# A mixture of experts computed for the two picked experts of each token alone, behind an attention block, on one core

## The chip, the cores and the metric

One Trainium2 chip, one of its cores. The time is that of one execution on the device, in microseconds (us). PE is the engine that multiplies matrices, DVE and ACT are the elementwise engines, POOL is GpSimd, SP issues transfers. A letter q behind an engine's name means its queue of instructions that aren't counted as busy (PEq, SPq).

## The reference

The input is 16 batches of 128 tokens with 128 features. The first half is a gated cross attention, the second half a gated mixture of experts with a shared expert:

```python
x = x + tanh(g_xattn) * attention(layernorm(x), ctx)          # 16 heads of 8
xf = layernorm(x)                                             # 2048 tokens x 128
scores = softmax(xf @ gate_w.T)                               # 8 experts
_, idx = top_k(scores + gate_b, 2)
expert = lambda i: silu((xf @ w1[i] + b1[i]) * (xf @ w3[i] + b3[i])) @ w2[i] + b2[i]   # hidden width 176
x = x + tanh(g_ffn) * (sum over the two picked: scores[i] * expert(i)  +  shared expert)
```

The reference computes all 8 experts for each token and weights six of them with zero. Everything is float32.

## The kernel before

The first half goes through `for j in range(FIRST_STEP, LAST_STEP + 1)`, twelve steps (j = -4 to 7), each engine with its own hand-written order of the work of five or six batch pairs at different stages: pair j + 4 is normalised, pair j + 3 projected, batch 2j + 2 scored, 2j exponentiated, pair j - 2 projected out, pair j - 3 normalised for the second half and routed. The scores are stacked by transfers from SP (`fill_stack`, `fill_max_rows`). Every wait is a semaphore with a written count, and each engine carries its list out in order.

The second half is dense. The hidden rows of the 8 experts and the shared one stand behind each other, 9 times 176 = 1584 rows, in TILES = 13 tiles of 128 rows, for CHUNKS = 4 chunks of 512 tokens: 52 tiles. To keep float32's accuracy in the fast number format each factor is cut into a high and a low part, and each product is done in three matmuls of 512 columns (L1211 to L1213 for both halves of the first layer, L1223, L1224 and L1229 for the second). One tile takes `copy_z3` (ACT, L693), `gate` (DVE, L949), `silu` (ACT, L700), `weigh` (DVE, L965, multiplies with the token's weight for that expert), `cut_hi` (ACT, L705) and `cut_hidden` (POOL, L530, subtracts the high part to get the low one, the last two tiles on DVE). `layer2(n - LAG)` runs four tiles behind `layer1(n)`. The tokens' weights come from `route` on DVE (23 small operations for each of three groups of batches), are turned by PE, stored to DRAM and read back by SP as broadcast rows (`fill_rows`, L404). The end of the attention (batch 15, the pairs 5 to 7 of the second norm and of the routing) is laid between the first tiles by `behind_attention`.

At the end of each chunk `copy_y`, `turn_y`, `finish` add the result to x1, and SP stores 256 KB (L413).

Of the kernel before, what the change touches and what calls it, by code (L numbers as in the profile page):

```python
# [8 lines left out]
I32 = mybir.dt.int32  # L9
ALU = mybir.AluOpType  # L10
# [26 lines left out]
WSLICE = TILES * P // PAIRS  # L37
SHARED_TILE = E * HID // P
assert SHARED_TILE * P == E * HID and SHARED_TILE == TILES - 2
REST = ROWS - (TILES - 1) * P  # L40
REST3 = 64
WEIGHT_RING = 4
Z_RING = 3
HID_SLOTS = 2
HID_RING = 5
LAG = 4
LATE_TILES = 2
# [4 lines left out]
ROUTED = slice(0, 4), slice(4, 8), slice(8, 16)  # L52
ROUTE_STEPS = 23

WEIGHTS_AT = {step: (2 * (step - 4), 2 * (step - 4) + 1) for step in range(4, 8)}


def build(nc, xc, mk, wqkvo, cols, rows, gate_w, ident, experts, expert_cols, out):
# [3 lines left out]
    routing = nc.dram_tensor("routing_scratch", (E, B * P), F32, kind="Internal").ap()  # L62

    with ExitStack() as ctx:  # L64
# [13 lines left out]
        z1_bank = [score_banks[:, 0, :], score_banks[:, 1, :], qk_bank[:, :]]  # L78
        z3_bank = [in_bank[:, :], prob_banks[:, 0, :], prob_banks[:, 1, :]]
        y_bank, yt_bank = value_bank, out_bank  # L80
# [7 lines left out]
        we_in = sb("we_in", [P, 2, 3, WSLICE])  # L88
        we_hi = sb("we_hi", [P, 3, TILES * P], F32R)
        we_lo = sb("we_lo", [P, 3, TILES * P], F32R)  # L90
        ecols_sb = sb("ecols_sb", [P, 3, TILES])
        rest_b3 = sb("rest_b3", [P, TILES])
# [3 lines left out]
        unused = sb("unused", [P, 1])  # L96

# [31 lines left out]
        xn2 = sb("xn2", [P, 2, D])  # L129
        xn2_t = sb("xn2_t", [P, 2 * P])  # L130
        x_hi = sb("x_hi", [P, B * P], F32R)
        x_lo = sb("x_lo", [P, B * P], F32R)
# [7 lines left out]
        r_pick = sb("r_pick", [P, B, E])  # L140
        r_sel = sb("r_sel", [P, 2, B, E])
        weight = sb("weight", [P, B, E])
        weight_rest = sb("weight_rest", [P, B, E])
        weight_parts = sb("weight_parts", [P, B, PARTS, E], BF16)
        weight_t = sb("weight_t", [E, CHUNK])
        weight_rows = sb("weight_rows", [P, WEIGHT_RING, CHUNK])
        last_rows = sb("last_rows", [P, CHUNK])


        z3 = stack[:, 0].rearrange("p w i t -> p (w i t)").bitcast(F32).rearrange("p (k t) -> p k t", t=CHUNK)  # L150
        z = stack[:, 2].rearrange("p w i t -> p (w i t)").bitcast(F32).rearrange("p (k t) -> p k t", t=CHUNK)
        hid = xin[:].rearrange("p k i c -> p k (i c)")
        act = sb("act", [P, Z_RING, CHUNK])
        act_last = sb("act_last", [P, CHUNK])
        hid_hi = sb("hid_hi", [P, HID_RING, CHUNK], F32R)
        hid_lo = sb("hid_lo", [P, HID_RING, CHUNK], F32R)
        y_t = sb("y_t", [P, CHUNK])
# [9 lines left out]
        s_bo = sem("s_bo")  # L167
        s_ones = sem("s_ones")
        s_rest = sem("s_rest")
        s_experts = sems("s_experts", 2)  # L170
        s_whi = sem("s_whi")
        s_wlo = sem("s_wlo")
# [48 lines left out]
        s_xhi = sem("s_xhi")  # L221
        s_xlo = sem("s_xlo")
        s_logit = sem("s_logit")
        s_logit_sb = sem("s_logit_sb")
        s_route = sem("s_route")
        s_route_exp = sem("s_route_exp")

        s_weight_t = sem("s_weight_t")
        s_weight_sb = sem("s_weight_sb")
        s_weight_dram = sem("s_weight_dram")  # L230
        s_rows = sems("s_rows", WEIGHT_RING)
        s_last_rows = sem("s_last_rows")
        s_z1 = sem("s_z1")
        s_z3 = sem("s_z3")
        s_z3_sb = sem("s_z3_sb")
        s_z = sem("s_z")
        s_act = sem("s_act")
        s_hid = sem("s_hid")
# [29 lines left out]
        def tile_of(n):  # L268
            return divmod(n, TILES)
# [1066 lines left out]
```

## Time and profile before

| | us |
|---|---|
| median of 3 runs (lowest, highest) | 290.06 (288.99, 294.22) |
| the profiled execution's own time | 288.95 |
| its span, first to last instruction | 286.9 |
| busy: PE, DVE, ACT, POOL | 230.7, 189.3, 167.7, 144.5 |

The span is what the profile divides into stretches; the 2.05 us between it and the execution's own time lie outside the instructions. Busy times are sums over the span, so they say little of a single stretch: the first 141 us are attention, the rest is the expert stretch. All transfers of this kernel are issued by SP and ACT; POOL issues none.

### The profile page before, as it was taken

Reading aid. Unit: us, or ns where it says so; the run is one execution under the profiler, and the core shown is the slowest. Engines: PE = TensorE matmul, PEld = TensorE weight load, DVE = VectorE, ACT = ScalarE, POOL = GpSimd, SP = SyncE. Lnnn points to the kernel's source line nnn. Section 1 sums busy time; section 2 is a strip of 40 time slices with the busy share of each in tenths; the row PEclk is TensorE's granted clock in tenths of the full one; section 3 lists DMA queues with packets and bytes.
Section 4 is the critical chain, followed back from the end, with each engine's and each line's share of the span. In section 5 each row is a group of like instructions: output and inputs, shape, how many; then the busy total and the mean of one; then the engine's idle time right before and its main releaser. Section 6 shows DMA issues by size and latency. Waiting matters only on the chain. (4 is left out here: it accounts for less than half of the span.)

```text
span 286.9 us, 5834 instructions
## 1 busy us (share of the span) xinstructions
PE 230.7 (80%) x2024; PEld 160.3 (56%) x2024; DVE 189.3 (66%) x388; ACT 167.7 (58%) x317; POOL 144.5 (50%) x177
## 2 busy tenths in 40 slices
PE   1705699978999896996687696987989989999973
PEld 0402345545566563564465474755867868888851
DVE  2773656768788885675326544459986878689973
ACT  2300235645557664466536464597778878888771
POOL 6836231424446264316323848346446776776760
PEclk9999858999999998697579988899999999999999
DMA  7477857686685857113402312111343145303401
GB/s 228 117 131 153 159 136 138 160 175 119 151 155 163 175 119 106 44 46 107 92 2 75 104 45 101 48 38 54 107 141 119 55 126 165 129 34 125 139 0 37
DMA packets 28237, 30.96 MB, mean 108 GB/s; under 512 B 4208, under 2 KB 20848, under 8 KB 28208
## 3 DMA queue, kind: packets, MB, share of 16 engines
q1 hardware_dynamic: 27712, 30.19, 42.8%
q10 hardware_dynamic: 496, 0.40, 0.5%
q8 instruction: 16, 0.26, 0.4%
q14 instruction: 13, 0.11, 0.1%
HBM read 25.07 MB, written 4.26 MB: 102 GB/s over the span
## 5 line engine op out<-in xcount | busy, mean ns | idle before, releaser
L530 POOL TENSOR_TENSOR hid_lo<-xin,hid_hi 128x512 fp32r<-128x512 f32 x50 | 72.9, 1462 | 51.2 <-ACT hid_hi L705 51.1
L792 DVE TENSOR_REDUCE neg_max<-score_banks 128x8 f32<-128x1024 f32 x32 | 39.0, 1219 | 18.4 <-PE score_banks L1041 18.4
L965 DVE SCALAR_TENSOR_TENSOR xin<-act,ecols_sb,weight_rows 128x512 f32<-128x512 f32 x44 | 43.4, 986 | 7.6 <-ACT act L700 3.7
L582 ACT ACTIVATE probs<-prob_banks 128x1024 f32<-128x1024 f32 x32 | 32.5, 1014 | 22.1 <-PE prob_banks L1041 22.0
L949 DVE SCALAR_TENSOR_TENSOR stack<-score_banks,ecols_sb,stack 128x512 f32<-128x512 f32 (+1 forms) x35 | 26.1, 747 | 24.9 <-PE score_banks L1213 17.3
L705 ACT ACTIVATE hid_hi<-xin 128x512 fp32r<-128x512 f32 x52 | 32.5, 624 | 8.9 <-DVE xin L965 8.9
L1058 PE MATMUL score_banks<-stack 48*128 48x128 bf16 x256 | 14.4, 240 | 21.9 <-issue 9.7
L700 ACT ACTIVATE act<-stack 128x512 f32<-128x512 f32 x48 | 30.0, 626 | 1.9 <-ACT weight_t L624 1.2
L693 ACT ACTIVATE stack<-prob_banks,ecols_sb 128x512 f32<-128x512 f32 x32 | 21.8, 682 | 14.9 <-PE prob_banks L1213 14.8
L1223 PE MATMUL bank<-hid_hi,we_hi 128*128 128x512 f32 x52 | 21.9, 421 | 4.1 <-ACT y_t L710 2.7
L1058 PEld LDWEIGHTS score_banks<-stack 48*128 48x128 bf16 x256 | 8.2, 102 | 29.4 <-issue 13.0
L1229 PE MATMUL bank<-hid_lo,we_hi 128*128 128x512 f32 x52 | 21.4, 411 | 2.1 <-POOL hid_lo L530 1.6
L1224 PE MATMUL bank<-hid_hi,we_lo 128*128 128x512 f32 x52 | 20.7, 399 | 0.0
L1080 PE MATMUL bank<-probs,v_one 128*32 128x128 f32 x512 | 19.5, 299 | 0.2 <-issue 0.2
L480 POOL TENSOR_TENSOR x_lo<-xn_t,x_hi 128x256 fp32r<-128x256 f32 x8 | 5.9, 734 | 27.0 <-ACT x_hi L604 27.0
L454 POOL TENSOR_TENSOR qk_parts<-qk_rest,qk_parts 128x512 bf16<-128x512 f32 x7 | 8.2, 1169 | 20.8 <-DVE qk_parts L781 20.8
L949 DVE SCALAR_TENSOR_TENSOR stack<-bank,ecols_sb,stack 128x512 f32<-128x512 f32 (+1 forms) x17 | 12.7, 746 | 7.9 <-ACT stack L693 6.6
L1080 PEld LDWEIGHTS bank<-probs,v_one 128*32 128x32 f32 x512 | 14.6, 119 | 2.6 <-issue 1.4
L1211 PE MATMUL bank<-x_hi,we_hi 128*128 128x512 f32 x32 | 13.3, 417 | 2.7 <-issue 2.7
L1068 PE MATMUL prob_banks<-stack 51*128 51x128 bf16 x256 | 13.8, 232 | 1.8 <-DMA stack<-max_t 1.8
L693 ACT ACTIVATE stack<-bank,ecols_sb 128x512 f32<-128x512 f32 x16 | 10.9, 679 | 7.5 <-PE bank L1213 7.5
L1041 PE MATMUL score_banks<-mask_swap,ident_bf 64*64 64x512 bf16 x64 | 14.6, 454 | 0.0
(143 smaller groups left out, 553.6 us busy)
## 6 DMA issues: line engine op xcount, KB each, us to landing
weight_rows<-routing_scratch SPq DMA_DIRECT2D x16, 256.0 KB, 3.2
stack<-parts_scratch SPq DMA_DIRECT2D x16, 192.0 KB
parts_scratch<-qk_parts SPq DMA_DIRECT2D x7, 384.0 KB, 4.0
we_in<-experts SPq DMA_DIRECT2D x7, 312.0 KB, 4.1
xin<-xc SPq DMA_DIRECT2D x8, 256.0 KB, 4.0
mask_in<-mk SPq DMA_DIRECT2D x8, 256.0 KB, 4.0
stack<-parts_scratch SPq DMA_DIRECT2D x16, 128.0 KB
weight_rows<-routing_scratch SPq DMA_DIRECT2D x8, 224.0 KB, 3.1
```

The source lines that it names most:

```text
L530: pool.tensor_tensor(hid_lo[:, n % HID_RING], hid[:, n % HID_SLOTS], hid_hi[:, n % HID_RING], ALU.subtract).then_inc(s_hid_lo, 1)
L582: act_e.activation(probs[:, n % PROB_RING], prob_banks[:, :, :], ACT.Exp, scale=QSCALE)\
L693: act_e.activation(z3[:, k], z3_bank[k], ACT.Identity, bias=ecols_sb[:, 1, m:m + 1])\
L700: act_e.activation(act_of(n)[0:k], z[0:k, n % Z_RING], ACT.Silu).then_inc(s_act, 1)
L705: act_e.activation(hid_hi[:, n % HID_RING], hid[:, n % HID_SLOTS], ACT.Copy).then_inc(s_hid_hi, 1)
L792: dve.tensor_reduce(neg_max[:, b % 2, :, 0, G * h:G * h + G], score_banks[:, :, :].rearrange("p g (h k) -> p g h k", h=G), AX.X, ALU.max, ...
L949: dve.scalar_tensor_tensor(z[0:i, k], z1_bank[k][0:i], ecols_sb[0:i, 0, m:m + 1], z3[0:i, k], ALU.add, ALU.mult).then_inc(s_z, 1)
L965: dve.scalar_tensor_tensor(hid[:, k], act_of(n), ecols_sb[:, 2, m:m + 1], rows_m, ALU.add, ALU.mult).then_inc(s_hid, 1)
L1058: pe.matmul(score_banks[:, g, n * P:(n + 1) * P], side(b, g, QROWS, 0, G * h + n), side(b, g, QROWS, 1, G * h + n), start=n == 0, stop=Fal ...
L1080: mm = pe.matmul(value_bank[32 * n:32 * n + 32, h * P:(h + 1) * P], v_one[:, b // 2 % STACK_RING, b % 2, at:at + 32], probs[:, (2 * b + h) ...
L1223: pe.matmul(y_bank[:, :], we_hi[:, 2, cols_m], hid_hi[:, k], start=m == 0, stop=False)
L1229: pe.matmul(y_bank[:, :], we_hi[:, 2, cols_m], hid_lo[:, k], start=False, stop=m == TILES - 1)\
```

## The change

The attention stays, except that PE projects and turns the last pairs through other banks (`tail_bank`) and that the norm of pairs 6 and 7 is written by DVE. The dense expert stretch is replaced.

- **Routing.** Five groups of batches (4, 4, 4, 2, 2) instead of three. DVE picks the two experts with its max and max-index operations (12 + 2 per batch steps a group). PE counts, with small products against a triangle and ones (`rank`, `count_all`), at which place of its expert's list each token stands. DVE turns it into a row number (`slot`).
- **Sending.** `send` writes, per batch and pick, 128 normalised token rows of 130 numbers (520 bytes: row, token number, weight) to the DRAM array `x_rows` by an indirect transfer issued by POOL: 32 of them.
- **Tables.** `tables` computes on DVE, in 15 dependent operations, from the counts of the experts which rows each of the ROUTED_TILES = 39 tiles of 128 places reads and which expert it belongs to.
- **Tiles.** An item u is a tile of 128 tokens: 16 of the shared expert (first layers before the loop) and 39 routed ones, tile r being item 16 + r. `fetch(r)` reads 128 rows by an indirect transfer; PE turns them (`turn_x`), multiplies with the expert's w1 and w3 in one plain float32 product of 352 columns, whose weights' address comes from a register (`load_expert`); ACT copies the w3 half, DVE multiplies, ACT takes the silu, PE turns and multiplies with w2, ACT weights the result (`weigh`), and `give_back(r)` writes 128 rows of 512 bytes to `y_rows` by a further indirect transfer. All 39 are carried out whether full or not; rows without a token fetch a dummy row, and their results are dropped.
- **End.** When all rows are back, SP reads `y_rows` (2 MB) in eight transfers, DVE adds both picks and the residual, SP stores.

The hidden biases go through DRAM once in three bfloat16 parts and enter each tile by one product of 352 columns. The weights are loaded once in plain float32; the cutting into high and low parts is gone everywhere in the second half.

Cut to its core:

```diff
-LAG = 4
-LATE_TILES = 2
...
+SLOTS = P
+ROUTED_TILES = (2 * B * P) // SLOTS + E - 1
+TOKENS = B * P
+DUMMY = E * TOKENS
+ROW = D + 2
+NO_TOKEN = 1 << 20
+X_RING = 8
+AHEAD = 5
+XT_RING = 2
+XTS_RING = 3
+Z_RING = 2
+HT_RING = 2
+HTS_RING = 3
+ACT_RING = 4
+Y_RING = 2
+YS_RING = 4
...
-ROUTED = slice(0, 4), slice(4, 8), slice(8, 16)
...
+ROUTED = slice(0, 4), slice(4, 8), slice(8, 12), slice(12, 14), slice(14, 16)
...
+    x_rows = nc.dram_tensor("x_rows", (DUMMY + 1, ROW), I32, kind="Internal").ap()
+
+    y_rows = nc.dram_tensor("y_rows", (2 * TOKENS, D), F32, kind="Internal").ap()
...
+                if j in (6, 7):
+                    for e in range(5) if j == 6 else range(5, E + 1):
+                        load_w2(e)
...
+            for k in range(YS_RING):
+                sp.wait_ge(s_y_row[k], 16 * len(range(k, ROUTED_TILES, YS_RING)))
+            for c in range(B // 4):
+                for pick in range(2):
+                    load_results(c, pick)
+            for c in range(B // 4):
+                store_result(c)
+            sp.wait_ge(s_out, 16 * (B // 4))
...
+            def send(group, picks=(0, 1)):
+                n = ROUTED[group]
+                if group == 0:
+                    pool.wait_ge(s_ids, 1)
+                pool.wait_ge(s_twin, n.stop // 2)
+                pool.wait_ge(s_route[group], route_steps(group))
+                for pick in picks:
+                    for b in range(n.start, n.stop):
+                        pool.indirect_dma_start(x_rows[:, :], bass.IndirectOffsetOnAxis(slot[:, pick, b:b + 1], 0),
+                                                xrow[:].bitcast(I32)[:, pick, b, :], None).then_inc(s_sent, 16)
...
+                if j == 7:
+                    send(0)
+
+            scale2(5)
+            normalise2(5)
+            scale2(6)
+            send(1, (0,))
+            scale2(7)
+            send(1, (1,))
+            for group in range(2, GROUPS):
+                send(group)
...
+            def fetch(r):
+                k = r % X_RING
+                if r == 0:
+                    pool.wait_ge(s_table, 2)
+                    pool.wait_ge(s_none_dram, 16)
+                    pool.wait_ge(s_sent, 16 * 2 * B)
+                if r >= X_RING:
+
+                    pool.wait_ge(s_xt, r - X_RING + 1)
+                    pool.wait_ge(s_y_sb, r - X_RING + 1)
+                    pool.wait_ge(s_y_row[(r - X_RING) % YS_RING], 16 * ((r - X_RING) // YS_RING + 1))
+                pool.indirect_dma_start(x_in[:].bitcast(I32)[:, k, :], None, x_rows[:, :],
+                                        bass.IndirectOffsetOnAxis(tile_rows[:, r:r + 1], 0)).then_inc(s_x_in[k], 16)
+
+            def give_back(r):
+                pool.wait_ge(s_y_sb, r + 1)
+                pool.indirect_dma_start(y_rows[:, :],
+                                        bass.IndirectOffsetOnAxis(x_in[:].bitcast(I32)[:, r % X_RING, D:D + 1], 0),
+                                        y_out[:, r % YS_RING, :], None, bounds_check=2 * TOKENS - 1, oob_is_err=False)\
+                    .then_inc(s_y_row[r % YS_RING], 16)
+
+            for r in range(AHEAD):
+                fetch(r)
+            for r in range(ROUTED_TILES):
+                if r + AHEAD < ROUTED_TILES:
+                    fetch(r + AHEAD)
+                give_back(r)
...
+            def copy_z3(u):
+                act_e.wait_ge(s_z, u + 1)
+                need(act_e, s_gate, u - Z_RING + 1)
+                act_e.activation(z3[:, u % Z_RING], z_bank[u % Z_RING][:, HID:H13], ACT.Copy).then_inc(s_z3_sb, 1)
...
+            def silu(u):
+                if u == 0:
+                    act_e.wait_ge(s_hid_ones, 2)
+                act_e.wait_ge(s_gate, u + 1)
+                need(act_e, s_ht, u - ACT_RING + 1)
+                src = shared_z[:, u] if shared(u) else gate_z[:, u % ACT_RING]
+                act_e.activation(hid[:, u % ACT_RING, 0:HID], src, ACT.Silu).then_inc(s_act, 1)
+
+            def weigh(r):
+                act_e.wait_ge(s_y, B + r + 1)
+                if r >= YS_RING:
+                    act_e.wait_ge(s_y_row[r % YS_RING], 16 * (r // YS_RING))
+                act_e.activation(y_out[:, r % YS_RING], y_bank[(B + r) % Y_RING], ACT.Copy,
+                                 scale=x_in[:, r % X_RING, D + 1:D + 2]).then_inc(s_y_sb, 1)
+
+            silu(0)
+            for v in range(ITEMS + 2):
+                if 0 <= v - B + 2 < ROUTED_TILES:
+                    copy_z3(v + 2)
+                if v + 1 < ITEMS:
+                    silu(v + 1)
+                if 0 <= v - B - 2:
+                    weigh(v - B - 2)
...
+            def gate(u):
+                dve.wait_ge(s_z3_sb, u + 1)
+                need(dve, s_act, u - ACT_RING + 1 if not shared(u) else 0)
+                k = u % Z_RING
+                to = shared_z[:, u] if shared(u) else gate_z[:, u % ACT_RING]
+                dve.tensor_tensor(to, z_bank[k][:, 0:HID], z3[:, k], ALU.mult).then_inc(s_gate, 1)
...
+            def copy_x_t(r):
+                dve.wait_ge(s_xt, r + 1)
+                need(dve, s_z, B + r - XTS_RING + 1)
+                dve.tensor_copy(x_t[:, r % XTS_RING], xt_bank[r % XT_RING]).then_inc(s_xt_sb, 1)
+
+            def copy_hid_t(u):
+                dve.wait_ge(s_ht, u + 1)
+                need(dve, s_y, u - HTS_RING + 1)
+                dve.tensor_copy(hid_t[:, u % HTS_RING], ht_bank[u % HT_RING]).then_inc(s_ht_sb, 1)
+
+            def add_shared(u):
+                dve.wait_ge(s_y, u + 1)
+                dve.scalar_tensor_tensor(x1[:, u, :], y_bank[u % Y_RING], tanh_g[:, 1:2], x1[:, u, :],
+                                         ALU.mult, ALU.add).then_inc(s_shared, 1)
+
+            for v in range(ITEMS + 2):
+                if 0 <= v - B + 3 < ROUTED_TILES:
+                    copy_x_t(v - B + 3)
+                if 0 <= v - B + 2 < ROUTED_TILES:
+                    gate(v + 2)
+                if v < ITEMS:
+                    copy_hid_t(v)
+                if 0 <= v - 2 < B:
+                    add_shared(v - 2)
+
+            def add_results(c):
+                rows_c = x1[:, 4 * c:4 * c + 4, :]
+                dve.wait_ge(s_y_in[c], 32)
+                dve.tensor_tensor(y_in[:, 0, 4 * c:4 * c + 4, :], y_in[:, 0, 4 * c:4 * c + 4, :],
+                                  y_in[:, 1, 4 * c:4 * c + 4, :], ALU.add).then_inc(s_sum, 1)
+                dve.wait_ge(s_shared, 4 * c + 4)
+                dve.wait_ge(s_sum, c + 1)
+                dve.tensor_tensor(rows_c, rows_c, y_in[:, 0, 4 * c:4 * c + 4, :], ALU.add).then_inc(s_result, 1)
+
+            for c in range(B // 4):
+                add_results(c)
...
+            def layer1(u, expert=None):
+                k = u % Z_RING
+                if u == 0:
+                    pe.wait_ge(s_bias, 32)
+                    pe.wait_ge(s_w13_shared, 32)
+                    pe.wait_ge(s_max, 2 * B)
+                if shared(u):
+                    pe.wait_ge(s_xn2_t_sb, u // 2 + 1)
+                    x, w, b = xn2_t[:, u * P:(u + 1) * P], w13_sb[:, E * H13:], b13_sb[:, E * H13:]
+                else:
+                    if u == B:
+                        pe.wait_ge(s_w13, 64)
+                    pe.wait_ge(s_xt_sb, u - B + 1)
+                    x = x_t[:, (u - B) % XTS_RING]
+                    w, b = w13_sb[:, bass.ds(expert * H13, H13)], b13_sb[:, bass.ds(expert * H13, H13)]
+                need(pe, s_gate, u - Z_RING + 1)
+                pe.matmul(z_bank[k], ones_bf[:], b, start=True, stop=False)
+                pe.matmul(z_bank[k], x, w, start=False, stop=True).then_inc(s_z, 1)
+
+            def turn_x(r):
+                pe.wait_ge(s_x_in[r % X_RING], 16 * (r // X_RING + 1))
+                need(pe, s_xt_sb, r - XT_RING + 1)
+                pe.transpose(xt_bank[r % XT_RING], x_in[:, r % X_RING, 0:D], ident_sb[:]).then_inc(s_xt, 1)
+
+            def turn_hid(u):
+                pe.wait_ge(s_act, u + 1)
+                if u == 0:
+                    pe.wait_ge(s_exp, 2 * B)
+                    pe.wait_ge(s_attn, B)
+                need(pe, s_ht_sb, u - HT_RING + 1)
+                for i in range(2):
+                    t = pe.transpose(ht_bank[u % HT_RING][:, i * P:(i + 1) * P], hid[:, u % ACT_RING, i * P:(i + 1) * P],
+                                     ident_sb[:])
+                t.then_inc(s_ht, 1)
+
+            def layer2(u, expert=E):
+                pe.wait_ge(s_ht_sb, u + 1)
+                if u == 0:
+                    pe.wait_ge(s_w2, N_W2)
+                    pe.wait_ge(s_logit_sb, PAIRS)
+                used = u - Y_RING + 1
+                need(pe, s_shared, min(used, B))
+                need(pe, s_y_sb, used - B)
+                for i in range(2):
+                    w = w2_sb[:, i, E * D:] if shared(u) else w2_sb[:, i, bass.ds(expert * D, D)]
+                    mm = pe.matmul(y_bank[u % Y_RING], hid_t[:, u % HTS_RING, i * P:(i + 1) * P], w,
+                                   start=i == 0, stop=i == 1)
+                mm.then_inc(s_y, 1)
...
+            rank(3)
+            layer1(8)
+            rank(4)
+            count_all()
+            for u in range(9, B):
+                layer1(u)
...
+            def load_expert(r):
+                if r == 0:
+                    pe.wait_ge(s_table, 2)
+                experts_of[r] = pe.value_load(tile_expert[0:1, r:r + 1], min_val=0, max_val=E - 1)
+
+            for v in range(ITEMS + 1):
+                if 0 <= v - B + 3 < ROUTED_TILES:
+                    load_expert(v - B + 3)
+                    turn_x(v - B + 3)
+                if 0 <= v - B + 2 < ROUTED_TILES:
+                    layer1(v + 2, experts_of[v - B + 2])
+                if v < ITEMS:
+                    turn_hid(v)
+                if 1 <= v:
+                    layer2(v - 1, experts_of.get(v - 1 - B))
```

## Rows read from the trace of the kernel before

**Rows 1.** The page: span, PE's busy time, the 40 slices of its clock and of DMA.
```profile
span 286.9 us, 5834 instructions
...
PE 230.7 (80%) x2024; PEld 160.3 (56%) x2024; DVE 189.3 (66%) x388; ACT 167.7 (58%) x317; POOL 144.5 (50%) x177
...
PEclk9999858999999998697579988899999999999999
...
GB/s 228 117 131 153 159 136 138 160 175 119 151 155 163 175 119 106 44 46 107 92 2 75 104 45 101 48 38 54 107 141 119 55 126 165 129 34 125 139 0 37
```

**Rows 2.** Stretches: us, PE, PEld, DVE, ACT, POOL busy (xinstructions), granted clock, DMA share, GB/s.
```profile
0.00:141.00 141.00, 106.72 (x1454) 65.27 (x1454) 93.04 (x243) 65.41 (x137) 60.22 (x108) 0.91 0.63 136
141.00:287.00 146.00, 124.02 (x570) 95.01 (x570) 96.25 (x145) 102.29 (x181) 84.29 (x70) 0.96 0.26 81
...
180.00:280.00 100.00, 92.72 (x414) 72.36 (x412) 77.71 (x112) 80.56 (x139) 62.54 (x43) 0.99 0.28 91
```

**Rows 3.** The chain that ended last, in the expert stretch: start us, us, what.
```profile
241.77 1.53 POOL hid_lo L530
243.31 0.52 issue
...
243.86 1.54 POOL hid_lo L530
```

**Rows 4.** Timeline at the end of the attention loop: start, us, instruction [idle before].
```profile
140.44 0.29 DVE L812 TENSOR_TENSOR attn<-bank,recip 128x128 f32<-128x128 f32 x1 [0.24 <-PE bank L1105]
```

**Rows 5.** The same for PE.
```profile
143.03 0.77 PE L1211 MATMUL bank<-x_hi,we_hi 128*128 128x512 f32 x1 [2.70 <-issue]
...
145.86 1.57 PE L1080 MATMUL bank<-probs,v_one 128*32 128x128 f32 x32
```

**Rows 6.** POOL's groups by form: busy us, mean ns of one, idle before.
```profile
L530 POOL TENSOR_TENSOR hid_lo<-xin,hid_hi 128x512 fp32r<-128x512 f32 x50 | 72.9, 1462 | 51.2 <-ACT hid_hi L705 51.1
...
L442 POOL TENSOR_SCALAR xn<-xin,nmean,rstd 128x128 f32<-128x128 f32 x16 | 7.1, 449 | 0.9
```

**Rows 7.** The instructions of line L530: min/median/max ns, first to last start.
```profile
L530 POOL TENSOR_TENSOR hid_lo<-xin,hid_hi x50: 1282/1372/1783, 154.8 to 277.7; 128x512 fp32r<-128x512 f32 x50
```

**Rows 8.** Timeline of SP's queue: start, us that the issues took.
```profile
129.94 0.41 SPq L363 DMA_DIRECT2D we_in<-experts  x1
...
131.38 1.50 SPq L351 DMA_DIRECT2D stack<-max_t  x2
```

**Rows 9.** DMA issues of the page: KB each, median us from issue to landing.
```profile
weight_rows<-routing_scratch SPq DMA_DIRECT2D x16, 256.0 KB, 3.2
```

**Rows 10.** A smaller one, from the fuller list of DMA issues.
```profile
weight_rows<-routing_scratch SPq DMA_DIRECT2D x8, 64.0 KB, 2.3
```

**Rows 11.** Timeline of PE, an fp32 product of 256 columns (two records) at 28 us.
```profile
28.92 1.06 PE L1025 MATMUL bank<-xn_t,w_sb 128*128 128x256 f32 x2
```

**Rows 12.** The same product at 67 us.
```profile
67.09 0.59 PE L1025 MATMUL bank<-xn_t,w_sb 128*128 128x256 f32 x2
```

**Rows 13.** Timeline of PE behind a pause.
```profile
177.76 0.66 PE L1119 MATMUL bank<-ident_sb,xn 128*128 128x128 f32 x2 [2.70 <-issue]
...
178.64 0.63 PE L1224 MATMUL bank<-hid_hi,we_lo 128*128 128x512 f32 x1
```

**Rows 14.** ACT's and DVE's groups by form: busy us, mean ns of one, idle before.
```profile
L600 ACT ACTIVATE xn_t<-bank 128x256 f32<-128x256 f32 x8 | 3.0, 379 | 0.8 <-PE bank L1119 0.8
...
L568 ACT ACTIVATE v_one<-bank 128x128 f32<-128x128 f32 x16 | 3.5, 277 | 3.9 <-PE bank L1031 3.8
...
L864 DVE TENSOR_TENSOR r_pick<-r_bias,r_max 128x32 f32<-128x32 f32 x4 | 0.8, 191 | 0.1
```

**Rows 15.** Timeline of the last microseconds, DVE and SP's queue.
```profile
283.48 0.69 DVE L976 TENSOR_TENSOR x<-bank,x 128x512 f32<-128x512 f32 x1 [2.09 <-PE bank L1235]
284.20 0.39 SPq L413 DMA_DIRECT2D out<-x  x1
```

More of the change, by code:

```diff
@@ L266, in batch_exists, with shared, w2_pieces, route_steps @@
             return 0 <= b < B
-        def tile_of(n):
-            return divmod(n, TILES)
-        def routed(n):
-            c, m = tile_of(n)
-            return SHARED_TILE * c + m
-        def spans(m):
-            for expert in range(m * P // HID, -(-(m + 1) * P // HID)):
-                yield expert, max(expert * HID - m * P, 0), min((expert + 1) * HID - m * P, P)
-        def row_dmas(n):
-            r = routed(n)
-            return sum(len(list(spans(t % SHARED_TILE))) for t in range(r % WEIGHT_RING, r + 1, WEIGHT_RING))
+        def shared(u):
+            return u < B
+        ITEMS = B + ROUTED_TILES
+        def w2_pieces(e):
+            for i, rows_n in ((0, P), (1, REST_ROWS)):
+                turn = min(P - (e * HID + i * P) % P, rows_n)
+                for first, to in (0, turn), (turn, rows_n):
+                    if first < to:
+                        yield i, first, to
+        N_W2 = 16 * (1 + sum(len(list(w2_pieces(e))) for e in range(E + 1)))
+        def route_steps(group):
+            return 12 + 2 * (ROUTED[group].stop - ROUTED[group].start)
+        def picked(group):
+            return route_steps(group) - 4
+        def tail_bank(k):
+            return (in_bank if k == 6 else prob_banks[:, 0] if k == 7 else out_bank)[:, 0:2 * P]
         def stored(k):
             return 16 * (k // 2 + 1) + (16 if k % 2 == 0 else 0)
-        def act_of(n):
-            return act_last[:] if n % TILES == TILES - 1 else act[:, n % Z_RING]
         def qk_of(k, w):
@@ new lines, in _ @@
+            copy_values(15)
+            copy_z3(2)
+            copy_xn2_t(5)
+            copy_z3(3)
+            copy_logits(5)
+            twin_rows(5)
+            copy_xn2_t(6)
+            copy_z3(4)
+            copy_attn_t(7)
+            copy_logits(6)
+            copy_z3(5)
+            twin_rows(6)
+            route_exp(2)
+            copy_z3(6)
+            route_exp(3)
+            copy_xn2_t(7)
+            copy_z3(7)
+            copy_logits(7)
+            route_exp(4)
+            copy_z3(8)
@@ L841, in route @@
-                for k in range(first, last + 1):
+                    return t[:, n].rearrange("p (n c) -> p n c", c=1).broadcast_to([P, batches_n, E])
+                for k in range(first, min(last, route_steps(group) - 1) + 1):
                     if k == 0:
@@ new lines, in _ @@
+            gate(9)
+            route(4, 14, 15)
+            tables()
+            for u in range(10, B):
+                gate(u)
+            def copy_x_t(r):
[6 more added lines that the diff above has]
+                dve.tensor_copy(hid_t[:, u % HTS_RING], ht_bank[u % HT_RING]).then_inc(s_ht_sb, 1)
@@ L1280, in _ @@
-            pe.wait_ge(s_result, CHUNKS - 1)
-            turn_y(CHUNKS - 1)
+            weigh_values(15)
+            project_out(6)
+            rank(1)
+            layer1(2)
+            turn_values(15)
+            turn_xn2(5)
+            layer1(3)
+            route(5)
+            turn_xn2(6)
+            layer1(4)
+            turn_attn(7)
+            route(6)
+            layer1(5)
+            project_out(7)
+            rank(2)
+            layer1(6)
+            turn_xn2(7)
+            layer1(7)
```

786 lines of the change are left out of this document (360 added, 426 removed).

## The prediction

> **What bounds the kernel now.** I read the page's busy times first: PE is busy for 230.7 of 286.9 us [rows 1]. Then the stretches: 141.0 us of attention, and 146.0 us of experts in which PE is busy for 124.0 us (85%), from 180 to 280 us for 92.7 of 100, at a granted clock of 0.99 [rows 2]. So the expert stretch is a dense one: 52 tiles in 146 us are 2.8 us each. The chain that ended last runs there from one POOL cut to the next with short gaps, 1.53 us of cut and a turn of 2.1 us (241.77 to 243.86) [rows 3]; PE and POOL are near each other. What a new stretch must beat is 146 us, counted from the end of the attention loop at 141 us, where DVE's division of batch 14 ends (140.44 plus 0.29) and PE goes on at 143.03 [rows 4, 5].
>
> **The sum is made along the order of the lists.** The new program has less arithmetic: 39 + 16 tiles of 128 tokens, each one product of 352 columns and small ones. I therefore looked in the four lists for who waits for whom, and found one ring of waits that goes round once per routed tile. POOL carries out fetch(r + 5), give_back(r), fetch(r + 6), give_back(r + 1), and so on. give_back(r) waits for weigh(r). ACT's list has weigh(r) behind copy_z3 of tile r + 4 (in turn v = r + 18 it is copy_z3(v + 2), silu(v + 1), weigh(v - 18)). That copy waits for layer1 of tile r + 4, and PE's list has this behind turn_x(r + 5) (in the same turn v: turn_x(v - 13), then layer1(v + 2)). turn_x(r + 5) waits for fetch(r + 5) to land, and that was issued behind give_back(r - 1). So each fetch is issued only after the fetch before it has landed and been worked on. Five tiles of lead don't help: the lead is used up by the five turns between a tile's turn_x and its weigh. The ring is: landing, turn_x, layer1, copy_z3, silu, weigh, give_back's issue, the next fetch's issue, landing. Nothing in it lies beside anything else in it.
>
> **A lap of the ring.**
> - PE. An fp32 product of 256 columns takes 1.06 us at 28 us and 0.59 us at 67 us [rows 11, 12]: these are the two levels, 1.2 and 2.4 GHz. Behind a pause of 2.70 us PE runs the next 512-column products at 0.63 us each from 177.76 on [rows 13]; in the ring PE pauses for some 4 us in each lap, so I take the lower level. 352 columns are then 1.06 + 96 x (0.85 / 256) = 1.4 us (at the higher 0.75), the bias product of 352 single-pass columns 0.3 (0.15), turn_x 0.3 (0.15; two turned blocks take 0.66 [rows 13]). Sum 2.0 us, at the higher level 1.05. Reading the register goes before turn_x and lies beside the landing.
> - ACT. A copy of 256 columns takes 0.379, one of 128 0.277 us [rows 14]; copy_z3 and silu (176) 0.31 each, weigh (128) 0.28: 0.9 us.
> - The two issues on POOL. The trace has no transfer issued by POOL. From below: SP spends 0.41 us on an issue, and 0.75 on one with many short rows [rows 8]. From above: POOL's own operations, 0.45 us for 128 x 128 and 1.46 for 128 x 512 [rows 6]. A list of 128 row addresses lies between; I take 1.0 us, the ends are 0.4 and 1.5. Two of them: 2.0 (0.8 to 3.0).
> - Landing. 64 KB from DRAM land 2.3 us after the start of SP's issue [rows 10]; less the issue of 0.4 that is 1.9 us (1.6 to 2.8; 256 KB take 3.2 [rows 9]).
> - Hops and extra waits between four engines: 0.3 us (0.1 to 0.5).
>
> Together 2.0 + 0.9 + 2.0 + 1.9 + 0.3 = 7.1 us, with the ends 4.5 (1.05 + 0.9 + 0.8 + 1.6 + 0.1) and 9.2. What PE has left of a turn (turning the hidden rows, layer2, some 1.5 to 2 us) is hidden in the 4 us in which it waits; if that cover went, the ring would still set the pace.
>
> The Trainium skill prices a part of this (DMA: Bandwidth & Descriptors, Latency and other measured facts): the first byte of a transfer comes after about 600 ns where hardware makes the descriptors and after about 1 us where software does. By that page a fetch would land 0.4 us later than SP's 2.3, at 2.7 against my 2.9; the lap would be 6.9 and the total some 7 us less.
>
> **Before the ring.** Attention loop: unchanged at 141. The dropped cuts (eight of ACT and eight of POOL) were off the chain, the extra issues of weights on SP (27 or so at 0.45) are partly before the last transfers of the scores: 0 +- 3 us. Then three things run side by side.
> - The last pair to its logits: 1.57 us of weighing values [rows 5], 0.7 of projecting, then eleven small steps of 0.3 to 0.8 us and seven shared first layers of some 1 us on PE between them: 141 + 17 = 158.
> - DVE's routing: about 50 operations, their starts 0.22 us apart (0.19 each [rows 14]), = 11, with the tables 15 x 0.3 = 4.5, with the waits on PE's ranks 2.5: 158 + 18 = 176.
> - POOL: 24 sends behind the loop (the first 8 lie in its last step) at 1.0 us, with some 10 us of waits: 176 also.
> PE's first layers 12 to 15 wait in the two z banks for gates that stand behind the tables: four at 1.4 us, 182. ACT's silu table 1.3, and 13 turns of shared items before the first turn_x, at 1.1 us (two turns, two short products, two copies): 198. Five more turns with a whole routed tile's work in them at 2.5 us: turn_x(5) at 210. Ends: 195 and 230 (the sends at 1.5 us make POOL the late one, at 188 plus the landing, of which the shared turns hide most).
>
> **The ring** turns for the fetches 6 to 38: 33 x 7.1 = 234 us, to 444.
>
> **Behind it.** Four and a half turns without fetches 8.5, weigh 0.3, give_back 1.0, its landing 2.0. Then 2 MB are read: the busiest slices move 160 to 228 GB/s [rows 1], I take 180: 11.6 us. The last two additions of 512 columns 1.4 (0.69 each [rows 15]), the store and the end 2.7 (284.20 to 286.9 [rows 15, 1]). Sum 27.5: span 472. With the 2.05 us that lie outside the span before, 474 us, against 288.95 of the profiled execution, which is 1.1 us under the median of the runs. So +185 us, and 474 stands for the median too.
>
> **Rivals.**
> - A: the clock doesn't fall. PE works in each lap, and two thirds of this trace's slices are at the full level [rows 1]. Against it stands the row behind a pause of 2.7 us [rows 13]. The lap is 0.95 shorter: 474 - 31 = 443.
> - B: the issues are dear or disturbed, 1.5 us and more. The cut of L530 takes 1.28 us at the least and 1.78 at the most [rows 7], 0.5 more where DVE works beside it. At 1.5 each, a lap is 8.1, 33 us more, and the sends give 8: 515. The Trainium skill has the mechanism (SBUF — State Buffer, Who interferes with whom): descriptors written by GpSimd wait while DVE holds the shared pair of ports, as in its copies in the fast mode. In the ring DVE's copies lie before weigh and mostly not beside the issues; so the row's 0.5 is the upper end by the page as well.
> - C: the ring is not closed, as some wait comes earlier than I read it, and each tile costs what the busiest engine needs: POOL 2 x 1.0, PE at the full level 1.8 plus the register read, 2.5 us. Then 198 + 39 x 2.5 + 27 = 323 + 2 = 325. For it: the written lead of five. Against: the lists, which are carried out in order.
> - D, the other side: with the ring open and the issues at the SP queue's 0.41 us, PE alone sets the pace at the full clock, 1.8 us a tile, and the cheap sends let the first routed tile start at 175. Then 175 + 39 x 1.8 + 27 + 2 = 274, faster. It decides from a turn below (289 - 2 - 27 - 175) / 39 = 2.2 us on, or 1.6 if the start is 198. Against it: one landing alone, 1.9 us, is more than that, and the ring has one in each turn.
> - E, the change doesn't do what it says, as most of the 39 tiles are empty: 4096 picks fill at least 32 of them, and empty ones are carried out as well. No time changes; no chance of its own.
>
> **How the numbers follow.** Forecast 0.55, A 0.14, B 0.20, C 0.08, D 0.03. The terms' ends for the forecast alone give 195 + 33 x 5.8 + 27 + 2 = 415 (issues at 0.6 each, landing at 1.6) to 230 + 33 x 8.4 + 30 = 537; A and B lie inside. I reach down to 395 for A with cheap issues and up to 545 for B with a late start; C and D, 0.11, stay outside with some 0.05 above. A change of more than about 2% is what a measurement of this kernel can tell: faster by that 0.02, within it 0.01, slower 0.97.
>
> **What would show it.** In the profile of the changed kernel POOL's indirect issues of the routed stretch should come in pairs, give_back and fetch back to back, some 1 us each, then a gap of about 5 us; turn_x should wait for the transfer into x_in in nearly every turn, and from the seventh routed tile on the distance of two turn_x should be about 7 us with a clock of about 0.5. ACT's weigh should follow copy_z3 and silu at once. turn_x(5) should stand near 210 us. The prediction is wrong if turn_x doesn't wait for the transfers, if the distance is under 4 us, or if POOL is busy throughout the stretch (then its issues, not the ring, are the bound). A start of the routed tiles far from 198 would be a miss of a size, not of the mechanism.

## The result, and the profile after

The new kernel takes 486.9 us (median of 4 runs, 485.5 to 488.8) against 289.5 for the kernel before: 1.687 times as long, with a 95% interval of 1.674 to 1.701 (one of the kernel before's four executions, 294.2 us, was in a slower state and is left out of the ratio). The forecast was 474.0 in a range of 395 to 545. The profiled execution has a span of 485.5 us where 472 was forecast.

The page of the kernel after, its counterparts to [rows 1] and [rows 6]. The fourth line shown is the chain that ended last, by line: the landing of the fetched rows in x_in has the largest share of it.

```profile
span 485.5 us, 6630 instructions
...
PE 261.6 (54%) x2114; PEld 176.6 (36%) x2114; DVE 163.6 (34%) x507; ACT 107.4 (22%) x294; POOL 168.1 (35%) x241
...
PEclk9756999999958568985557556575575655756575
...
DMA x_in<-x_rows,tile_rows 18%; PE score_banks L1355 11%; POOL y_rows L661 7%; DMA stack<-parts_scratch 3%; PE score_banks L1354 3%; ACT hid L829 2%; ACT y_out L835 2%; PE bank L1383 2%; PE prob_banks L1360 2%; PE bank L1360 2%; SPq L424 2%
...
L661 POOL DMA_INDIRECT y_rows<-y_out,x_in x39 | 39.2, 1006 | 196.3 <-ACT y_out L835 195.1
...
L1360 PE MATMUL prob_banks<-ident_sb,x_in 128*128 128x128 f32 x20 | 8.9, 447 | 76.8 <-DMA x_in<-x_rows,tile_rows 76.6
...
L1360 PE MATMUL bank<-ident_sb,x_in 128*128 128x128 f32 x19 | 8.5, 449 | 71.7 <-DMA x_in<-x_rows,tile_rows 71.3
```

No engine is busy for more than 54% of the span, where PE had 80% before. L1360 is `turn_x` (its two banks make two groups). PE waited 76.6 + 71.3 = 147.9 us in front of it for the transfer into x_in; POOL waited 195.1 us in front of `give_back` (L661) for ACT's `weigh` (L835). These two waits are each other's cause, which the chain shows.

The stretches, columns as in [rows 2]:

```profile
141.00:206.00 65.00, 45.26 (x300) 32.42 (x298) 35.41 (x152) 17.87 (x55) 33.28 (x39) 0.77 0.10 32
...
240.00:440.00 200.00, 83.36 (x260) 59.45 (x260) 25.05 (x78) 21.12 (x78) 52.26 (x53) 0.59 0.07 17
```

In 200 us of routed tiles PE is busy for 42% at a granted clock of 0.59, a mean of times at the full level of 2.4 GHz and times at the lower of 1.2; before, it was 93% at 0.99 [rows 2]. The chain of waits through one lap there:

```profile
299.00 1.01 POOL y_rows L661
300.00 0.30 issue
300.31 2.54 DMA x_in<-x_rows,tile_rows
...
302.89 0.47 PE prob_banks L1360
303.37 0.29 PE score_banks L1354
303.66 1.19 PE score_banks L1355 x2
...
305.08 0.34 ACT hid L829
305.42 0.27 ACT y_out L835
...
305.72 0.03 POOLq L661
305.75 0.53 issue
306.28 0.04 POOLq L655
306.32 0.17 issue
306.49 1.01 POOL y_rows L661
```

This is the forecast's ring: give_back, fetch, landing, turn_x, the bias product (L1354) and layer1 (L1355), copy_z3 (from 304.87), silu (hid), weigh (y_out), give_back. From one give_back to the next it is 306.49 - 299.00 = 7.49 us. `turn_x(0)` starts at 197.49, `turn_x(5)` at 205.79, `turn_x(38)` at 458.34; between the last two lie 33 laps of 7.65 us on average, 7.465 in the median of all distances.

A few laps are longer, the last three of all (8.44 to 8.48) most plainly. The chain at the fetch of tile 37, and below it the timeline of the last microseconds:

```profile
446.31 3.50 DMA x_in<-x_rows,tile_rows
```
```profile
469.18 0.98 POOL L661 DMA_INDIRECT y_rows<-y_out,x_in  x1 [0.30 <-issue]
471.41 5.25 SPq L479 DMA_DIRECT2D stack<-y_rows  x8
475.28 0.69 DVE L1164 TENSOR_TENSOR stack<-stack 128x512 f32<-128x512 f32 x1 [10.31 <-DMA stack<-y_rows]
...
482.06 0.69 DVE L1168 TENSOR_TENSOR x<-x,stack 128x512 f32<-128x512 f32 x1
```

The landing took 3.50 us in place of 2.54. The three laps end on tiles 36 to 38, in which all 128 places are empty, so that all read the one dummy row: with the reference's inputs the eight experts' lists fill 36 tiles, and the five other laps of 7.95 us and more end on tiles 16, 19, 22, 27 and 29, which hold 30 to 53 tokens. From the last `turn_x` on the rest of the tiles, the last give_back (469.18), the reads of y_rows by SP and DVE's additions follow each other. The end needs 485.5 - 458.34 = 27.2 us.

### The profile page after: what moved, and what is told of

Its sections match the earlier page's. It is cut to its first block, busy times and chain, and to the rows that moved or that the text cites. A ratio compares the mean times of both kernels' runs of the same rounds, so it can differ in the third digit from the quotient of the medians.

```text
span 485.5 us, 6630 instructions
## 1 busy us (share of the span) xinstructions
PE 261.6 (54%) x2114; PEld 176.6 (36%) x2114; DVE 163.6 (34%) x507; ACT 107.4 (22%) x294; POOL 168.1 (35%) x241
## 4 chain that ended last, share of the span: by engine, by line
PE 32%; DMA 26%; issue 14%; POOL 9%; DVE 6%; ACT 6%; SPq 5%; POOLq 1%; ACTq 0%; DVEq 0%
DMA x_in<-x_rows,tile_rows 18%; PE score_banks L1355 11%; POOL y_rows L661 7%; DMA stack<-parts_scratch 3%; PE score_banks L1354 3%; ACT hid L829 2%; ACT y_out L835 2%; PE bank L1383 2%; PE prob_banks L1360 2%; PE bank L1360 2%; SPq L424 2%; PE bank L1246 2%; PE score_banks L1224 2%; PE score_banks L1207 2%; DVE neg_max L893 2%
## 5 line engine op out<-in xcount | busy, mean ns | idle before, releaser
L661 POOL DMA_INDIRECT y_rows<-y_out,x_in x39 | 39.2, 1006 | 196.3 <-ACT y_out L835 195.1
L727 ACT ACTIVATE z<-score_banks 128x176 f32<-128x176 f32 x55 | 17.3, 317 | 264.4 <-PE score_banks L1355 264.4
L1383 PE MATMUL bank<-w_sb,hid_t 128*128 (+1 forms) x220 | 49.7, 369 | 1.4 <-DVE x L1148 1.0
L1360 PE MATMUL prob_banks<-ident_sb,x_in 128*128 128x128 f32 x20 | 8.9, 447 | 76.8 <-DMA x_in<-x_rows,tile_rows 76.6
L1355 PE MATMUL score_banks<-w_sb,x_t 128*128 x78 | 50.2, 744 | 0.0
L1360 PE MATMUL bank<-ident_sb,x_in 128*128 128x128 f32 x19 | 8.5, 449 | 71.7 <-DMA x_in<-x_rows,tile_rows 71.3
L1383 PEld LDWEIGHTS bank<-w_sb,hid_t 128*128 128x128 f32 x220 | 44.6, 282 | 3.3 <-DVE hid_t L1144 2.5
L656 POOL DMA_INDIRECT x_in<-x_rows,tile_rows x39 | 37.8, 969 | 13.7 <-issue 11.6
L553 POOL DMA_INDIRECT x_rows<-xrow,slot x32 | 31.6, 988 | 14.0 <-issue 8.1
L1360 PEld LDWEIGHTS prob_banks<-ident_sb,x_in 128*128 128x128 f32 x20 | 3.5, 176 | 81.7 <-DMA x_in<-x_rows,tile_rows 81.3
L944 DVE TENSOR_TENSOR gate_z<-score_banks,z 128x176 f32<-128x176 f32 x39 | 13.3, 341 | 55.3 <-ACT z L727 55.3
L1360 PEld LDWEIGHTS bank<-ident_sb,x_in 128*128 128x128 f32 x19 | 3.4, 177 | 76.7 <-DMA x_in<-x_rows,tile_rows 75.9
L1354 PE MATMUL score_banks<-b_sb,ones_bf 128*128 (+1 forms) x55 | 24.9, 452 | 3.2 <-DVE shared_z L944 3.2
L1355 PEld LDWEIGHTS score_banks<-w_sb,x_t 128*128 128x128 f32 x78 | 21.3, 296 | 0.7
```

The lines of the kernel that those rows point to most:

```text
L553: pool.indirect_dma_start(x_rows[:, :], bass.IndirectOffsetOnAxis(slot[:, pick, b:b + 1], 0), xrow[:].bitcast(I32)[:, pick, b, :], None).t ...
L656: pool.indirect_dma_start(x_in[:].bitcast(I32)[:, k, :], None, x_rows[:, :], bass.IndirectOffsetOnAxis(tile_rows[:, r:r + 1], 0)).then_inc ...
L661: pool.indirect_dma_start(y_rows[:, :], bass.IndirectOffsetOnAxis(x_in[:].bitcast(I32)[:, r % X_RING, D:D + 1], 0), y_out[:, r % YS_RING, ...
L727: act_e.activation(z3[:, u % Z_RING], z_bank[u % Z_RING][:, HID:H13], ACT.Copy).then_inc(s_z3_sb, 1)
L1354: pe.matmul(z_bank[k], ones_bf[:], b, start=True, stop=False)
L1355: pe.matmul(z_bank[k], x, w, start=False, stop=True).then_inc(s_z, 1)
```

## The experiments

The theory is the ring, as forecast. Its rivals: POOL's issues themselves set the pace, the clock does, or the lead in the buffers does without a ring. "Distance" is that between the starts of two `turn_x`; its median is taken over all 38. A time is one run where no range stands with it. The kernel before, run beside them, had medians of 288.2, 292.5 and 289.3 us in the three series; the kernel after was not run again there, and `turn_x(0)` lies anywhere between 195.4 and 202.3 us in these runs. So small differences are read from the distances in the traces, and not from the totals.

**1. A ring of buffers for 16 tiles instead of 8, the lead as it was.**

```diff
-X_RING = 8
+X_RING = 16
```

> Sixteen places for fetched tiles (X_RING = 16) with the lead of five unchanged. Ring of waits: nothing changes, as the lead and not the places closes the ring: two turn_x remain 7.4 to 8.5 us apart, total 485 to 489 us. Rival 'the places': if fetch waits for a place (for the landing of the rows of three tiles before) the lap shortens, by the 0.3 to 2 us of that wait, total 420 to 475.

Measured: 491.5 us, above the 485 to 489 expected, and a distance of 7.43 (before the edit 7.465). The buffers don't bound. The 4.6 us more lie ahead of the ring: `turn_x(0)` starts 4.5 us later, at 202.03, and the first send already stands at 130.2 instead of 125.7, in the attention, whose code is unchanged. Its cause stays open: the clock was 0.91 instead of 1.00 there from 60 to 100 us, but with a lead of 7 `turn_x(0)` came at 202.25 with a clock of 1.00 in the same stretch.

**2, 3, 4. The same buffers with a lead of 6, 7 and 10.**

```diff
-AHEAD = 5
+AHEAD = 6
```

(7 and 10 in the other two.) By the lists a lead of 5 lets one tile into each lap, 6 lets in two, 7 three.

> Sixteen places and a lead of six. Ring of waits: fetch(r + 6) is now issued behind give_back(r - 1), which needs only turn_x(r + 4), so one lap of 7.45 us carries two tiles: turn_x 3.7 us apart, 32 turns of it save 120 us, total 355 to 370. Rival 'POOL or PE set the pace': a lead of one more changes nothing, or a lap shortens by at most one issue (1.3 us), total 445 to 487.

> A lead of 7 with a ring of 16 lets three tiles into each lap. The ring alone would give 7.45 / 3 = 2.5 us a tile; POOL's two issues with their gaps cost 2.57 (as in the run with a lead of 10), so the two limits meet here and the distance of two turn_x should be 2.6 to 2.9 us: 206 + 33 x 2.75 + 29 = 326, range 314 to 332. If something other than ring and POOL sets the pace between a lead of 6 (3.53 us a tile) and one of 10, the distance stays at 3.0 or more and the time over 335.

> Sixteen places and a lead of ten. Ring of waits: a lap would carry six tiles, 1.25 us each, which is under what the engines need, so the next bound shows: POOL's two issues with their gaps, 2 x 1.28 = 2.56 us a tile, total 312 to 328, still slower than before. Rival 'PE sets the pace': PE needs 3.2 us a turn at the lower clock and the total is 340 to 350. If the lap is not the cause at all, 440 or more.

| lead | us | distance, median | |
|---|---|---|---|
| 5 | 486.9 | 7.465 | |
| 6 | 351.0 | 3.53 | 7.465 / 2 = 3.73 |
| 7 | 325.5 | 2.585 | 7.465 / 3 = 2.49 |
| 10 | 310.6 (310.3 to 312.9) | 1.7, then 2.6 | ring open |

One number changed by one takes 136 us away (140.5 against run 1, which has the same buffers but started its tiles 4.7 us later). That is the ring, and only the ring: none of POOL's, PE's or ACT's work is less. The lead of 6 is under its 355 to 370 as well; a lap with its two tiles is 7.2 us on average from `turn_x(6)` on, shorter than 7.65, and PE's clock in it is higher:

```profile
210.00:320.00 110.00, 64.77 (x303) 46.55 (x304) 29.09 (x91) 24.36 (x90) 61.51 (x63) 0.89 0.14 36
```

The lead of 10 came out under its 312 to 328, at 1.084 times the kernel before (1.072 to 1.095). What bounds it then, POOL's timeline and two stretches (columns as in [rows 2]):

```profile
239.49 0.97 POOL L656 DMA_INDIRECT x_in<-x_rows,tile_rows  x1 [0.30 <-issue]
240.76 1.01 POOL L661 DMA_INDIRECT y_rows<-y_out,x_in  x1 [0.30 <-issue]
242.08 0.97 POOL L656 DMA_INDIRECT x_in<-x_rows,tile_rows  x1 [0.30 <-issue]
```
```profile
196.00:222.00 26.00, 25.49 (x150) 19.16 (x151) 14.69 (x51) 10.21 (x37) 13.98 (x15) 1.00 0.13 38
230.00:280.00 50.00, 38.26 (x192) 25.39 (x192) 18.31 (x58) 16.91 (x58) 38.12 (x40) 1.00 0.19 48
```

To 222 us the tiles come at 1.7 us: PE is busy for 25.49 of 26, fed from the tiles fetched ahead. Then POOL issues back to back, 1.01 + 0.30 + 0.97 + 0.30 = 2.6 us a tile with its gaps, and sets the pace. The clock is 1.00 in both stretches, without anything having been done for it.

**5. The ring opened at another place: ACT carries out weigh before copy_z3 and silu of its turn.**

```diff
+                if 0 <= v - B - 2:
+                    weigh(v - B - 2)
                 if 0 <= v - B + 2 < ROUTED_TILES:
                     copy_z3(v + 2)
                 if v + 1 < ITEMS:
                     silu(v + 1)
-                if 0 <= v - B - 2:
-                    weigh(v - B - 2)
```

> ACT's list alone is turned: weigh of tile r stands ahead of copy_z3 of tile r + 4 and silu of tile r + 3; the lead is five, the places eight. Ring of waits: weigh(r) no longer needs turn_x(r + 5); the ring now goes over layer2(r) and carries two tiles, (5.05 us from weigh to the landing + 3.2 us of PE's turn) / 2 = 4.1 us a tile, total 360 to 380. Rival 'the order on ACT is harmless, the transfers' latency is paid once per tile anyway': only the 0.6 us of copy and silu leave the lap, 33 x 0.6 = 20 us, total 465.

Measured: 360.1 us, distance 3.43 in the median; over the 33 laps from `turn_x(5)` on it is 3.86 on average, (331.03 - 203.69) / 33, where 4.1 was expected and the kernel after has 7.65. The lead is still 5. Its chain shows the ring that is left:

```profile
307.22 0.33 PE prob_banks L1360
307.55 0.20 PE score_banks L1354
307.74 0.65 PE score_banks L1355 x2
308.40 0.22 PE bank L1369 x2
308.62 0.46 PE bank L1383 x4
...
309.10 0.38 ACT y_out L835
```

ACT's weigh no longer stands behind the copy of a younger tile; what it waits for now is layer2 (L1383), and PE's list has that behind the `turn_x` of the tile four on. That one was fetched right behind the give_back two tiles back. So a lap takes in two tiles, for 7.7 us together. With ACT's order the lap was one tile each, as the forecast had read it. Together with the lead of 10:

> Both openings of the ring at once: a lead of 10 with a ring of 16, and ACT's weigh ahead of copy_z3 and silu. With the lead of 10 alone the distance of two turn_x was 2.26 us and the time 310.6. If ACT's order no longer matters once the ring is open, nothing changes: 307 to 313. If the late weigh still held give_back back, the tiles come 0.1 to 0.2 us closer and the tail starts sooner: 302 to 307. It stays above the 290 of the kernel before in both cases, since the routed tiles start at 196 and 39 of them at PE's or POOL's 2 us or more end after 274, with 27 us behind them.

Measured: 311.4 (308.4 to 315.0), 1.085 times the kernel before (1.073 to 1.097), within 1% of the lead alone. Once the ring is open, ACT's order makes no difference that these runs can tell.

**6. The dummy row as 128 rows, one for each place of a tile.** `x_rows` gets 127 more of them, and `tile_rows` is limited to DUMMY + the partition's number; no result depends on it.

```diff
-sp.dma_start(x_rows[DUMMY:DUMMY + 1], no_token[:].bitcast(I32))
+sp.dma_start(x_rows[DUMMY:DUMMY + P], no_token[:].bitcast(I32))
```

> The places without a token fetch 128 different dummy rows instead of one. In the changed kernel the laps that end on a tile with 30 to 53 tokens took 7.95 to 8.4 us and those on an empty tile 8.45, the full ones 7.45. Theory 'one row read many times lands late': all laps return to 7.4 to 7.5, some 7 us less in all, total 478 to 482 us. Rival 'a tile with few tokens is slower for another reason (its dropped results, its weights)': the laps of these tiles stay at 8 to 8.5, total 485 to 488.

Measured: 480.5 us, distances of 7.40 to 7.59 in all laps but the first of the ring (6.85; 6.80 in the kernel after). The fetches (L656) and their landings, of the kernel after and of this one (min/median/max):

```profile
L656 POOL DMA_INDIRECT x_in<-x_rows,tile_rows x39: 944/971/1001, 185.2 to 454.8; - x39
...
DMA to landing us min/median/max: 2.4/2.5/3.5
```
```profile
DMA to landing us min/median/max: 2.4/2.5/2.6
```

The long laps were fetches in which many places read one DRAM row: 1 us more for a whole tile of them. Their share is the difference of the 33 laps, 252.6 - 246.7 = 5.9 us.

**7. PE kept busy in its pauses.** 18 products of 256 columns a turn, which nobody reads, behind layer2.

```diff
+                if v >= B + 2:
+                    pe.wait_ge(s_xt_sb, min(v - B + 4, ROUTED_TILES))
+                    for _ in range(18):
+                        pe.matmul(qk_bank[:, 256:512], ones_bf[:], b13_sb[:, 0:256], start=True, stop=True)
```

> 18 spare products of 256 columns per routed turn on PE, behind layer2, while it waits for the next fetch; nobody reads their result. Theory: they lift the granted clock to the higher level; turn_x, the bias product and the product of 352 columns then take 1.1 us instead of 2.0 and a lap 6.5 to 6.7 us, total 455 to 462. Rival 'PE's part of the lap isn't a matter of the clock': the laps stay at 7.45, total 485 to 490. If the fillers stand in front of a turn_x whose rows have landed, the laps grow instead.

Measured: 475.2 us, distance 6.815, which misses the 455 to 462. The clock of the whole span rose from 0.70 to 0.86 only: some laps stayed at 7.4 or so. Where it was full, the chain has (in place of 0.47, 0.29 and 1.19):

```profile
311.72 0.33 PE prob_banks L1360
312.05 0.19 PE score_banks L1354
312.24 0.67 PE score_banks L1355 x2
```

1.95 us became 1.19, and the lap 6.77 (give_back at 307.78 and 314.55). So the low clock is a consequence of the ring and gives it 0.7 us a lap; it isn't what bounds.

**8, 9. What an indirect issue costs, and whether the sends set the start.** Eight more sends of 128 rows into a spare array behind the 32:

```diff
             for group in range(2, GROUPS):
                 send(group)
+            send(3, to=x_spare)
+            send(4, to=x_spare)
```

> Eight sends more, to an array that nobody reads, at the end of the sends: 8 x 1.27 = 10.1 us of POOL. The first fetch landed at some 188 us, the first turn_x stood at 197.5. Theory 'the shared items set the start': 9.5 us of cover, the first turn_x moves by 0 to 1.5 us, total 485 to 489. Rival 'POOL's sends set the start': it moves by the full 10 us, total 495 to 498.

Measured: 489.4 us, just above the 485 to 489 expected, with `turn_x(0)` at 195.35. That is 2.1 us earlier than in the kernel after, but only because this execution's attention ended sooner (silu's table was loaded at 180.44 instead of 183.09). PE now waits for the first two tiles, which it doesn't in the kernel after:

```profile
195.35 0.33 PE L1365 MATMUL prob_banks<-ident_sb,x_in 128*128 128x128 f32 x1 [0.71 <-DMA x_in<-x_rows,tile_rows]
...
198.06 0.33 PE L1365 MATMUL bank<-ident_sb,x_in 128*128 128x128 f32 x1 [1.71 <-DMA x_in<-x_rows,tile_rows]
```

Counted from silu's table, `turn_x(0)` comes 0.5 us later than in the kernel after and `turn_x(5)` 2.0. So of the ten us of sends some eight were covered, and the cover is then used up: in the kernel after the shared items on PE set the start, with POOL close behind. The other run makes the eight extra ones short, of 32 and 64 rows by turns:

```diff
+            for b in range(8, B):
+                n = 64 if b % 2 else 32
+                pool.indirect_dma_start(x_spare[:, :], bass.IndirectOffsetOnAxis(slot[0:n, 0, b:b + 1], 0),
+                                        xrow[:].bitcast(I32)[0:n, 0, b, :], None).then_inc(s_sent, 16)
```

> Adds eight sends of 32 and 64 rows (four each) to a spare array behind the 32 sends; the output doesn't depend on them. Measures whether POOL's 0.97 us for an issue of 128 rows go by the rows. If they do, the issues take about 0.25 and 0.5 us; if the price is one of the instruction, all take 0.9 or more. I expect a mixture with most of it fixed: 0.7 and 0.8 us. The routed tiles start at 195 to 200 as before and the time is 484 to 490.

Measured: 486.2 us; `turn_x(0)` waits 1.82 us for its transfer here, the same used-up cover. POOL's timeline, an issue of 128 rows, one of 32 and one of 64:

```profile
180.24 0.96 POOL L555 DMA_INDIRECT x_rows<-xrow,slot  x1 [0.30 <-issue]
181.51 0.87 POOL L648 DMA_INDIRECT x_spare<-xrow,slot  x1 [0.30 <-issue]
182.68 0.92 POOL L648 DMA_INDIRECT x_spare<-xrow,slot  x1 [0.30 <-issue]
```

A quarter of the rows costs nine tenths of the time: nearly all of the price is the instruction's, more so than with the 0.7 and 0.8 expected.

**10. A deeper lead of 20** (24 buffers, with the 128 dummy rows), to see whether the rest can be hidden.

> A lead of twenty with 24 places, and the spread dummy rows. With a lead of ten POOL was without a gap from 215 on, 2.57 us a tile. Theory 'POOL's issues are the bound, 1.28 us each': ten fetches more lie in POOL's idle time before 206 us, of which some five fit, total 300 to 306 us, still slower than before. Rival 'the landing of the returned rows (ACT waited for it 40 us in all) is the bound': nothing changes, 308 to 312. If something else hid, under 295.

Measured: 305.0, 306.9, 310.1 and 310.6 us, at 1.054 times the kernel before (1.037 to 1.071); the two shorter ones lie at the upper end of the 300 to 306 expected. The profiled execution is one of the longer two, and its attention ended late (last send at 186.9 instead of 182.1). In it the tiles took 79.7 us from `turn_x(0)`, at 202.3, to `turn_x(38)`, at 282.0; with the lead of 10 they took 85.9. POOL's 78 issues lie between 190.0 and 292.3, 1.3 us each: this is the floor that a longer lead can't remove. Only among the last dozen, when no fetch is left, does POOL wait between issues; PE then turns a tile each 1.7 us.

No version beats the kernel before, whose slowest execution of all took 294.2 us. With POOL out of the way, PE's 1.71 us a tile would give, as an estimate, 196 + 38 x 1.71 + 27 + 2 = 290 us: even. Fetching tiles by plain transfers from SP, which would take half of POOL's issues off, wasn't tried.

## Why the prediction was right, and where it was off

By its own steps:

- **The ring** was right: the signs that the forecast named are in the profile (pairs of issues, turn_x waiting for x_in in nearly every turn, weigh right behind silu, a clock of 0.59 where about 0.5 was named), and the runs with the leads and with ACT's order open it at the places it named.
- **The lap**, 7.1 forecast, is 7.49 in the lap shown. PE's sum of 1.95 (2.0) is in part luck: turn_x took 0.47 (0.3) and the product of 352 columns 1.19 (1.4), and the two errors cancel. ACT's 0.82 (0.9, 304.87 to 305.69) was right, and so was 1.0 for an issue between its ends 0.4 and 1.5 (1.01 and 0.97). The landing behind the issue is 2.54 - 0.97 = 1.57 (1.9). Missed: **hops, 0.3 with an upper end of 0.5, measure 0.87**, of which 0.80 are between ACT's end at 305.69 and POOL's start at 306.49; and the 0.30 us between POOL's two issues had no term at all. Those two add 0.57 + 0.30 = 0.87, the others take 0.48 back.
- **The number of equal laps**: the mean is 7.65, since the partly and wholly empty tiles land up to 1 us later. Rival E had the empty tiles, and said that they change no time. That was wrong by 5.9 us. Ring: 252.6 us (forecast 234), of the 18.6 more some 13 by the lap (33 x 0.39), the rest by the one dummy row.
- **Before the ring**: turn_x(0) at 197.5 (198): the first layer of item 15 ended at 182.7 (182), silu's table took 1.28 (1.3), and 13 turns of shared items from 184.78 on took 0.98 each (1.1). turn_x(5) came at 205.8, not 210: the term of 2.5 us a turn measured 1.66, as the clock was still full (`turn_x` 0.27 to 0.33 each).
- **POOL's sends** ended at 183.1 (176), again by the gaps: 1.27 us from one to the next where 1.0 was taken. The shared turns hid them, as forecast, with some 8 us to spare (experiment 8).
- **The tail** took 27.2 (27.5).
- Sum of the span: 205.8 + 252.6 + 27.2 = 485.6 (485.5 before rounding), against 210 + 234 + 27.5. The start came 4 us early and took part of the ring's miss back.
- **The range.** Its upper end was added up with laps of 8.4 us, for which the forecast gives no terms; its own upper ends give 9.2, and with them 564 us and not 537. The measured time doesn't test this.

**The rivals.** A (the clock stays high) is refuted: 0.59 in the ring. Experiment 7 sizes it: 0.7 us a lap, not 0.95. B (issues of 1.5 us, disturbed) is refuted: give_back's and fetch's longest issues are 1.03 and 1.00 us. The Trainium skill's rule that GpSimd's descriptor writes wait while DVE holds the shared ports (SBUF — State Buffer, Who interferes with whom) isn't contradicted; in this ring DVE is busy for 25 of 200 us, so that little could meet. The sends, issued while DVE was routing, took 0.95 to 1.24 us; no run here shows whether the ports were the reason. C and D (ring open) are what the lead of 10 shows: the floor is then POOL with its gaps, 2.6 us a tile (C had 2.5), and 310.6 us (C had 325, since PE ran the first fifteen turns at 1.7). D's decision point of 1.6 us with a start at 198 is close to what PE alone does at 1.7, so even its best case would have been no gain.

The second rule that was weighed stood nearer than the forecast's own term. The fetch landed 2.5 us after the start of its issue in the median; by the Trainium skill (DMA: Bandwidth & Descriptors, Latency and other measured facts) an estimate is 0.4 over SP's row of 2.3 [rows 10], 2.7, and the forecast took 2.9. The lap came out longer than by either, as a hop of 0.87 and the gap stand in neither.

## What to carry to other kernels

A written lead of n tiles is worth only what the engines' own lists leave of it: follow a younger tile through every in-order list until it meets the older tile's last step, and count the tiles that one lap lets in. Here one more turn of lead was worth 136 us. Where an engine has been waiting, add what it takes from the end of its wait to the start of its next instruction (0.77 us here). And before splitting work into many pieces, look for a fixed price on each: gathering by token saved arithmetic here, and paid for it with two issues of 1.3 us a tile, all given by POOL.

## What the runs showed of the hardware

- An indirect issue from POOL holds it for 0.97 to 1.01 us for 128 rows, 0.92 for 64, 0.87 for 32, and two of them have a gap of 0.30.
- After POOL's wait for weigh is met, 0.77 us pass before the issue starts (305.72 to 306.49); two short instructions of its queue lie in them, and no run separates their part from the rest. The first send shows the same: DVE's slot is written at 149.26, the send starts at 150.03. Where what POOL waits for is already there, only the gap of 0.30 is seen.
- An indirect read in which all 128 places take one DRAM row lands in 3.5 us, one with 128 different rows in 2.5.
- With pauses of 4 us and more in each turn PE was granted 0.59 over 200 us. With spare products in these pauses it was 0.86, and with a lead of 10 and a turn of 1.7 to 2.6 us 1.00 (196 to 222 and 230 to 280).
